# Mixer tile numbering at the turn of a batch element, sums of the last token, and rotation and feed-forward in one block

### What is the reference?

```python
# mixer, B x L x 512 -> B x L x 512; 32 heads of 64, 8 groups, state 32
zxbcdt = (hidden_states @ W_in + b_in) * mup_vector
z, xBC, dt = ...                       # 2048, 2048 + 2*256, 32 columns
conv = lax.conv_general_dilated(xBC_t, conv_w[:, None, :], (1,), [(K - 1, 0)], ...)   # K = 4
xBC = silu(conv + conv_b)              # x, Bm, Cm
dt = softplus(dt + dt_bias)
a = exp(dt * -exp(A_log))
states = lax.associative_scan(combine, (a, db), axis=1)[1]     # db = dt * x * B
y = einsum('blhps,blhs->blhp', states, Ch) + D_param * x
y = y * silu(z)
var = mean(yg * yg, axis=-1)           # per group
y = (yg * rsqrt(var + EPS)) * norm_w
return y @ W_out + b_out
# feed-forward
x = fwht(x * SU_ug) / SCALE
x_up = x @ W_up.T * (Wscale_ug[:INTER] * SCALE)
x_gate = x @ W_gate.T * (Wscale_ug[INTER:] * SCALE)
x = silu(x_gate) * x_up
x = fwht(x * SU_dp) / SCALE
x = x @ W_down.T * (Wscale_dp * SCALE)
```

### Which lines change?

In the mixer the norm of the last unit takes one tile number instead of three, and the two spare numbers go to the last z tile of the turn. The small product that sums B times C of the last token moves from the front of the C-times-B products into `heads`, behind the wait for the weighing; `tail_weights` waits for `heads`. The two blocks of rotation and feed-forward become one; the rotation uses the six banks `pu`, `pgt`, `pd`, the load order changes, and mean, square, variance, root and high part of the first element are placed behind turns 2, 3, 5, 6 and 8 of the rotation's twelve.

```diff
     def x(b, g):
-        return 7 if g == GROUPS - 1 else 0
+        return 5 if g == GROUPS - 1 else 0
     def z(b, g):
-        return 9 if g == GROUPS - 1 else 3 if Mamba.sums(b, g) else 2
+        return 7 if g == GROUPS - 1 else 3 if Mamba.sums(b, g) else 2
-    def tiles(g):
-        return 3 if g == GROUPS - 1 else 1
...
-            def project_z(tile, q, g):
+            def project_z(tile, q, g, count=1):
                 for j in range(2):
-                    project(tile + j, (q + j) % PB, 2 * g + j)
+                    project(tile + j, (q + j) % PB, 2 * g + j, count if j else 1)
...
-            def heads(n, s):
+            def heads(n, s, tails_of=None):
                 pe.wait_ge(weighted, n + 1)
+                if tails_of is not None:
+                    pe.wait_ge(tailp_done, 4 * tails_of + 4)
+                    nc.tensor.matmul(pg[:, 400:408], ones[:, :], tailp[:, :, :].rearrange("p t r -> p (t r)"),
+                                     start=True, stop=True)
...
                     def c_times_b():
-                        if g == 0:
-                            pe.wait_ge(tailp_done, 4 * b + 4)
-                            nc.tensor.matmul(pg[:, 400:408], ones[:, :], tailp[:, :, :].rearrange("p t r -> p (t r)"),
-                                             start=True, stop=True)
...
                     if g == GROUPS - 1:
                         sums()
                         if not last(b):
                             pe.wait_ge(xn_in, 16 * (b + 2))
-                            project_bc(tile + 3, q + 3, 0)
+                            project_bc(tile + 1, q + 1, 0)
                         heads(u, g % 2)
                         if not last(b):
-                            project_bc(tile + 3, q + 3, 1)
+                            project_bc(tile + 1, q + 1, 1)
                             project_x(tile + x, q + x, 0)
-                            project_z(tile + z, q + z, 0)
+                            project_z(tile + z, q + z, 0, 3)
...
-                        heads(u, g % 2)
+                        heads(u, g % 2, b if g == 0 else None)
...
             def gates(tile, q, b, g, count=1):
-                      bias=vb[:, c:c + 1]).then_inc(tile_free, 1)
+                      bias=vb[:, c:c + 1]).then_inc(tile_free, count if j else 1)
...
-            def deviation(tile, q, w, count):
-                act.wait_ge(tile_full, tile + count)
+            def deviation(tile, q, w):
+                act.wait_ge(tile_full, tile + 1)
...
             def tail_weights(b):
+                dve.wait_ge(heads_done, 8 * b + 1)
                 dve.wait_ge(tail_in, 16 * b + 16)
...
-def rotate_phase(nc, t, scratch, ffn):
...
 def ffn_phase(nc, t, scratch, keep, ffn, out):
+        rot = pu + pgt + pd
+        MEAN_AT, SQUARE_AT, VAR_AT, ROOT_AT, HIGH_AT = 2, 3, 5, 6, 8
...
         def _(sp):
-            sp.dma_start(h1[:, 0, :, :], scratch["h1"][0]).then_inc(h1_in[0], 16)
+            sp.dma_start(had[:, :], t["hadamard"]).then_inc(had_in, 16)
+            for n, (kind, c) in enumerate(turns):
+                if n >= SLOTS:
+                    sp.wait_ge(rotated, 4 * (n - SLOTS + 1))
+                sp.dma_start(wst[:, n % SLOTS, :, :], ...).then_inc(w_in[n % SLOTS], 16)
+                if n == 0:
+                    for dst, src in ((su, "SU_ug"), (sd_in, "SU_dp"), (ws_ug, "Wscale_ug"), (ws_dp, "Wscale_dp")):
+                        sp.dma_start(dst[:, :], t[src]).then_inc(small_in, 16)
+                if n == 1:
+                    sp.dma_start(h1[:, 0, :, :], scratch["h1"][0]).then_inc(h1_in[0], 16)
...
-            mean(0)
-            var(0)
+            for n, (kind, c) in enumerate(turns):
+                pe.wait_ge(w_in[s], 16 * (n // SLOTS + 1))
+                for q in range(4):
+                    if 4 * n + q >= 6:
+                        pe.wait_ge(w_lo_done, 4 * n + q - 5)
+                    nc.tensor.matmul(rot[(4 * n + q) % 6][:, :], had[:, :], wst[:, s, :, width * q:width * (q + 1)],
+                                     start=True, stop=True).then_inc(rotated, 1)
+                if n == MEAN_AT:
+                    mean(0)
+                if n == VAR_AT:
+                    var(0)
+            pe.wait_ge(w_lo_done, 4 * len(turns))
...
-            rotate_phase(nc, t, scratch, ffn)
             ffn_phase(nc, t, scratch, keep, ffn, out)
```

More of the change, by code:

```diff
@@ L747, in norm @@
         return 0 if g == GROUPS - 1 else 2
-    @staticmethod
-    def tiles(g):
-        return 3 if g == GROUPS - 1 else 1
     @staticmethod
@@ L980, in _, with split_mm @@
         def _(pe):
-            def split_mm(dst, first, stop, w_hi, w_lo, x_hi, x_lo):
+            def split_mm(dst, first, stop, w_hi, w_lo, x_hi, x_lo, count=1):
                 for k in range(first, stop):
@@ L986, in split_mm, with project @@
                                                stop=k == stop - 1 and m == 2)
-                ins.then_inc(tile_full, 1)
-            def project(tile, q, cols):
+                ins.then_inc(tile_full, count)
+            def project(tile, q, cols, count=1):
                 if not static(tile) or tile >= PB:
@@ L994, in project @@
                 split_mm(pi[q][:, 0:L], 0, KT, lambda k: keep["w_hi"][:, k, cols], lambda k: keep["w_lo"][:, k, cols],
-                         lambda k: xn[:, 0, k, :], lambda k: xn[:, 1, k, :])
+                         lambda k: xn[:, 0, k, :], lambda k: xn[:, 1, k, :], count)
             def project_bc(tile, q, j):
@@ L1021, in heads, with norm @@
                 ins.then_inc(heads_done, 1)
-            def norm(tile, q, w, count):
+            def norm(tile, q, w):
                 pe.wait_ge(sq_summed, 2 * w + 2)
@@ L1030, in norm @@
                                                start=True, stop=True)
-                ins.then_inc(tile_full, count)
+                ins.then_inc(tile_full, 1)
             def out_project(tile, q, b, j, halves):
@@ L1086, in sums @@
                         if Mamba.sums(b, g):
-                            norm(tile + nt, (q + nt) % PB, Mamba.duo(b, g), Mamba.tiles(g))
+                            norm(tile + nt, (q + nt) % PB, Mamba.duo(b, g))
                     if g == GROUPS - 1:
@@ L1108, in _ @@
             batches(pe, batch)
-            end = Mamba.base(NB - 1, 7) + 3
-            norm(end, end % PB, UNITS // 2 - 1, 1)
+            end = Mamba.base(NB - 1, 7) + 1
+            norm(end, end % PB, UNITS // 2 - 1)
             pe.wait_ge(tile_free, end + 3 - PB)
@@ L1162, in silu_b, with gates @@
                 A(bs[:, :, :], acc[:, 1, :, :], ACT.Silu).then_inc(activated, 1)
-            def gates(tile, q, b, g):
+            def gates(tile, q, b, g, count=1):
                 u = 8 * b + g
@@ L1179, in pair_bc @@
                 project_pair(tile + 2 * j, q + 2 * j, 10 * b + j, ZT + 2 * (1 - j), j)
-            def deviation(tile, q, w, count):
-                act.wait_ge(tile_full, tile + count)
+            def deviation(tile, q, w):
+                act.wait_ge(tile_full, tile + 1)
                 if not (static(w) and w == 0):
                     act.wait_ge(rs_out, 16 * w)
-                A(sd[:, :], pi[q % PB][:, 0:L1], ACT.Sqrt, bias=eps[:, 0:1]).then_inc(tile_free, count)
+                A(sd[:, :], pi[q % PB][:, 0:L1], ACT.Sqrt, bias=eps[:, 0:1]).then_inc(tile_free, 1)
                 if not (static(w) and w == 0):
@@ L1236, in batch @@
                     if g == GROUPS - 1:
-                        deviation(tile + nt, q + nt, Mamba.duo(b, g), Mamba.tiles(g))
+                        deviation(tile + nt, q + nt, Mamba.duo(b, g))
                         if not last(b):
-                            pair_bc(tile + 3, q + 3, b + 1, 0)
+                            pair_bc(tile + 1, q + 1, b + 1, 0)
                         square(u - 1, (g - 1) % 8, pair_norm)
                         if not last(b):
-                            pair_bc(tile + 3, q + 3, b + 1, 1)
+                            pair_bc(tile + 1, q + 1, b + 1, 1)
                             silu_c(b + 1)
@@ L1246, in batch @@
                             silu_x(Mamba.pair(b + 1, 0), 0, b + 1, 0)
-                            gates(tile + z, q + z, b + 1, 0)
+                            gates(tile + z, q + z, b + 1, 0, 3)
                     else:
@@ L1268, in _ @@
                 high(UNITS - 8 + g, g)
-            deviation(end, end, UNITS // 2 - 1, 1)
+            deviation(end, end, UNITS // 2 - 1)
             for g in range(4, 8):
@@ L1385, in batch @@
                         p = 10 * b + 10
-                        convolve(p, 0, ZT + 2, tile + 3)
-                        convolve(p + 1, 1, ZT, tile + 5)
+                        convolve(p, 0, ZT + 2, tile + 1)
+                        convolve(p + 1, 1, ZT, tile + 3)
                         convolve(p + 2, 0, 0, tile + Mamba.x(b, g))
@@ L1398, in _ @@
             batches(dve, batch)
-            invert(UNITS // 2 - 1, Mamba.base(NB - 1, 7) + 3)
```

(81 more changed lines are left out.)

### Where does the old version spend its time?

One profiled execution on the slowest core, in us unless ns is written; L12 is line 12 of the kernel. 1 busy time (PEld: TensorE's weight loads), 2 busy tenths in 40 slices (PEclk: granted clock), 3 DMA queues, 4 the chain that ended last, 5 costly groups with the idle time before them and its releaser, 6 DMA issues. The chain is left out here.

```text
span 3270.4 us, 66365 instructions
## 1 busy us (share of the span) xinstructions
PE 2874.6 (88%) x24456; PEld 2399.4 (73%) x24456; DVE 2066.4 (63%) x3288; ACT 1362.6 (42%) x2498; POOL 1119.2 (34%) x1310
## 2 busy tenths in 40 slices
PE   0674648999999999999999999779999999999999
PEld 0673536787778777787777877538888888888888
DVE  7784669888888888889888888353322232222322
ACT  1113625555555555555555555353222232222321
POOL 3651304554455554555555555500000100000000
PEclk9999968999999999999999999889999999999999
DMA  2037723333333333333333333240000000000000
GB/s 59 0 52 195 233 57 105 108 105 96 105 104 111 104 101 102 105 113 102 104 102 102 116 102 103 78 155 14 14 14 27 14 14 14 14 27 14 14 14 14
DMA packets 132929, 247.71 MB, mean 76 GB/s; under 512 B 16000, under 2 KB 83200, under 8 KB 132352
## 3 DMA queue, kind: packets, MB, share of 16 engines
q1 hardware_dynamic: 130304, 234.78, 24.3%
q10 hardware_dynamic: 2304, 8.42, 0.7%
HBM read 195.96 MB, written 47.19 MB: 74 GB/s over the span
## 5 line engine op out<-in xcount | busy, mean ns | idle before, releaser
L985 PE MATMUL m_pi<-m_xn,w_hi 128*128 128x257 f16 x4608 | 816.7, 282 | 46.9 <-ACT m_sd L1185 28.7
L985 PE MATMUL m_pi<-m_xn,w_lo 128*128 128x257 f16 x2304 | 645.1, 280 | 0.0
L985 PEld LDWEIGHTS m_pi<-m_xn,w_hi 128*128 128x128 f16 x4608 | 443.6, 100 | 150.4 <-issue 40.5
L1303 DVE SCALAR_TENSOR_TENSOR m_acc<-m_xb,m_cw,m_acc 128x257 f32<-128x257 f32 x960 | 491.0, 578 | 98.6 <-ACT m_acc L1137 98.4
L1321 DVE TENSOR_TENSOR_SCAN m_dec<-m_dec,m_ident 128x386 f32<-128x386 f32 x512 | 459.8, 938 | 0.0
L1748 ACT ACTIVATE f_sg<-f_pg,ws_ug 128x257 f32<-128x257 f32 x256 | 122.1, 477 | 752.5 <-PE f_pg L1663 752.3
L1800 DVE SCALAR_TENSOR_TENSOR f_mid<-f_pu,ws_ug,f_sg 128x257 f32<-128x257 f32 x256 | 124.2, 485 | 461.3 <-PE f_pu L1663 461.3
L1663 PE MATMUL f_pg<-f_x,ug_hi 128*128 128x257 f16 x2048 | 358.7, 276 | 30.6 <-issue 23.7
L1663 PE MATMUL f_pu<-f_x,ug_hi 128*128 128x257 f16 x2048 | 360.0, 276 | 0.0
L1135 ACT ACTIVATE m_xb<-m_pi,m_vb,m_vm 128x257 f32<-128x257 f32 x320 | 180.3, 564 | 268.6 <-PE m_pi L985 265.5
L1663 PE MATMUL f_pu<-f_x,ug_lo 128*128 128x257 f16 x1024 | 282.2, 276 | 0.0
(11 more groups left out here) (244 smaller groups left out, 5469.7 us busy)
## 6 DMA issues: line engine op xcount, KB each, us to landing
m_dec<-scratch_a SPq DMA_DIRECT2D x128, 772.0 KB, 4.4
p_wst<-in_W_in SPq DMA_DIRECT2D x16, 576.0 KB, 5.7
m_rs<-scratch_rs SPq DMA_DIRECT2D x64, 129.0 KB, 3.4
p_hb<-scratch_h SPq DMA_DIRECT2D x16, 514.0 KB, 7.2
scratch_xn<-p_xsp ACTq DMA_DIRECT2D x16, 514.0 KB, 5.3
m_xn<-scratch_xn SPq DMA_DIRECT2D x16, 514.0 KB, 5.3
m_hb<-scratch_h SPq DMA_DIRECT2D x64, 128.5 KB, 4.8
scratch_h<-m_h SPq DMA_DIRECT2D x64, 128.5 KB, 3.9
```

The costliest lines, as they stand in the source:

```text
L985: ins = nc.tensor.matmul(dst, w(k), x(k), start=k == first and m == 0, stop=k == stop - 1 and m == 2)
L1303: STT(out=acc[:, slot, j, :], in0=xb[:, slot, j, k:k + L], scalar=cw[:, c + j, k:k + 1], in1=acc[:, slot, j, :], op0=ALU.mult, op1=ALU.add ...
```

### How long did it take before?

| | before |
|---|---|
| time, median of 3 | 3272.61 us (3272.22 to 3275.0) |
| profiled execution: own time | 3272.23 us |
| profiled execution: span of the trace | 3270.4 us |
| TensorE matmul busy | 2874.6 us, 88% |
| VectorE busy | 2066.4 us, 63% |
| ScalarE busy | 1362.6 us, 42% |
| GpSimd busy | 1119.2 us, 34% |
| mean granted TensorE clock | 0.965 |

### What did the forecast say?

VectorE's chain of convolutions, scan and weighing was taken to limit the turns, and VectorE to set the rotation's end. 3272.6 - 23 (fifteen turns) - 17 (seam) = 3232 us; range 3221 to 3245 in 8 of 10 cases.

### What happened to the run time?

The kernel now needs 0.77% less time.

| | before | after |
|---|---|---|
| time, median | 3272.41 us | 3248.18 us (3242.63 to 3249.43) |
| ratio | | 0.9923 (0.9907 to 0.9938) |
| profiled execution: own time, span | 3272.23, 3270.4 us | 3247.6, 3245.8 us |
| mean granted TensorE clock | 0.965 | 0.968 |

What follows compares the result with a forecast made beforehand.

Steps and rivals of the forecast that it cites:

- TensorE's second wait of a turn: Mixer turn, before the last token's sums: 24.9 us in all for the activated x tile; C-times-B products run there.
- the new waits: Mixer turn: for both gates of the last z tile and tail weights behind the heads; claimed to fall where VectorE is busy.

### Why was the prediction wrong?

The forecast was 3232 us, 40 us less; measured were 24 us. It named the right places: the mixer's fifteen turns from one batch element to the next, and the seam between rotation and feed-forward. One part of the change that it counted at nothing cost 22 us. Three of the turns run in straight code, twelve at the return of a loop. "Weighing" is VectorE's product that TensorE's heads wait for, and "C-times-B" are the two TensorE products that the weighing needs.

- **The seam: right.** Forecast was 17 us, from moving the 19.7 us between the rotation's end and the first wide product into the rotation, at the price of about 4 us of VectorE's time. With the merged block alone the kernel took 3251.3 us against 3267.9 us, 16.6 us less. VectorE sets the end of the rotation, as said, and its rotation work became 4.6 us longer (from the start of the rotation to VectorE's last low part 48.3 us before, 52.9 us after). From there to the first wide product it was 19.7 us before and is 0.1 us now.

- **The tile numbers: right in mechanism, too small.** With the norm on one bank TensorE's 1.9 us wait for the square root goes away, 26.8 us in all. The prediction let 1.4 to 1.9 us a turn reach the end and counted 23 us. With the merged block in, the tile numbers alone gave 30.3 us (3251.3 to 3221.1 us), 2.0 us a turn. What was left out is the clock. In 4 of the 12 loop turns of the kernel before, the products behind that wait ran at half clock. Windows of the kernel before in one of them, behind the wait:

```profile
747.00:748.50 1.50, 0.44 (x4) 0.93 0.00 0
748.50:750.00 1.50, 1.50 (x9) 0.50 0.00 0
750.00:751.50 1.50, 1.50 (x9) 0.50 0.00 0
```

Nine instructions in 1.5 us instead of sixteen; such turns took 23.3 to 23.6 us from the last weighing of one element to the first of the next instead of 21.8 to 22.1, some 1.6 us more each, 6 us in four turns. Without the wait all loop turns took 20.2 to 20.7 us.

- **The failed step: the tail product's move.** The prediction read TensorE's second wait of a turn (24.9 us in all) as one for the activated x tile, let the two C-times-B products "run in the second" wait, and took the new waits to "fall where VectorE is still busy", at no cost. The code of the kernel before has no such wait for the x tile there; TensorE waited for four small products of VectorE (in the last turn they ended at 1992.16 us and TensorE went on at 1992.31), and at a loop's return it stands still in the same place anyway. Moving the small product that sums the last token from the front of the C-times-B products into the heads, behind the weighing, cost some 22 us: with tile numbers and merged block but the product at its old place the kernel took 3221.1 us (ratio 0.986), the full change has 0.992. **This is the main cause of the shortfall.** What the traces show of it:
  1. The gain did not exist in twelve of fifteen turns. Where the loop returns, TensorE stood still for 1.5 to 2.1 us in front of the C-times-B products although their inputs were there; only in the three straight turns did they start at once and the gap shrink, to 0.8 us. Even there the next weighing came no earlier: 18.5 and 18.7 us behind the last one in the second and the last turn, against 18.5 and 18.3 us with the product at its old place.
  2. The product itself, 0.3 us, now lies behind the weighing, where TensorE sets the pace: the step from the first to the second weighing rose from 10.33 to 10.63 us in the loop turns even where nothing else happened, 12 x 0.3 = 3.6 us. In the three straight turns it did not rise.
  3. TensorE waited longer for the weighing (32.4 us in all against 15.6), its clock fell to 1.2 GHz behind that wait in 8 of 12 loop turns (none before), and each of these took about 1.5 us more, one of them 3 us, 14 us in all. With 16 products without a purpose issued in front of that wait, none of the six turns in which they left no long wait had it, and four of the six in which 1.9 to 2.4 us were left.

  The added wait on VectorE has a share that belongs to no work at all: it made VectorE's code in front of the loop one instruction longer, and the stall at each return of the loop grew from 1.5 to 2.4 us. Taking one instruction out elsewhere moved the stall back and gave 5 us; putting one into the kernel without the tail move cost 6 us. Within each of these pairs the intervals overlap; the two agree, and so does the time over the turns in the traces. That leaves about 17 us for the order of the work (ratio 0.9908 against 0.9857 with VectorE's code at the same place).

- **The sum.** 16.6 (merged block) + 30.3 (tile numbers) - 17 (order of the tail product) - 5 (place in the code) = 25 us; measured 24 us.

- **What stays open.** Why the clock falls in some turns and not in others with the same wait (2.20 us without, 2.17 us with, in the changed kernel; with the product at its old place even waits of 3.05 and 3.20 us without) is not settled. The run with the 16 products shows a long wait as a condition, not as one that is enough. Nor is why the order of the tail product sets it off more than the longer stall does: with the stall at 2.4 us and the product at its old place only 2 of 12 turns had it.

### What carries over to other kernels?

An engine that stands still at the return of a loop for no visible cause cannot use work that is moved into that gap; look at loop turns and straight turns apart before counting on it. The name that a profile gives for a wait is an inference: compare it with what the code waits for there, since here it named the x tile for a wait that was for something else. A small product moved from in front of a wait to behind it costs its length each time, and where it lengthens a TensorE wait it can cost the clock as well. Before crediting or blaming a change by a few microseconds, look whether it shifted code in front of a loop: one instruction more or less on an engine is a cheap control experiment.

### What did the runs show of the hardware?

- **A loop's place in the code has a price.** One extra instruction of VectorE, executed once, changed 12 stalls from 1.5 to 2.4 us. With longer TensorE code in front of the feed-forward's loop (16 more products in the mixer's first unit) one of the two stalls at each of its five returns was gone, and the half clock around it: the stretch behind the last weighing fell from 1177 to 1150 us, more than the whole change brought. The profile's instruction queue had 230 packets in all kernels with ten such stalls, and 225 here with five. The Trainium skill, "Runtime: NRT & Kernel Launch", section "Instruction fetch mechanics", says that code comes in by blocks and that a taken branch out of the blocks at hand stalls for a fetch; stalls at the returns of loops, packets that fall with them and the effect of one instruction agree, though no run shows the fetch itself. It also says that this is a reason to prefer full unrolling; with six more turns in straight code the kernel was some 51 us faster than the changed one by the ratios (0.9766 against 0.9923). Which addresses are good ones no run here was made to show.
- **Waits near 2 us cost clock, sometimes.** In the kernel before, a wait of 1.91 us was followed by the 1.2 GHz level in 4 of 12 loop turns, and one of 1.7 to 2.3 us some 14 us behind it in all twelve; in the changed kernel the wait for the weighing, mostly 1.8 to 2.5 us, was in 8 of 12. The low level lasted some 3 to 4 us, in a few turns twice that. The Trainium skill, "TensorE: Matmul & The Clock Gate", section "HAM oscillation — how this bites in real kernels", describes gaps after which each next burst starts at the low clock; its example has DMA waits of about 3 to 5 us. The traces agree in kind, and show it for waits of 1.6 to 2.5 us, which look harmless in the profile's mean clock of 0.965 and 0.968.
